# Routing of thirty batches in turns inside the last three attention rounds, and of two batches inside the gathered attention

### Which function is being tuned?

```python
def route(x, routing_token, num_tokens):
    s = jnp.einsum('bnd,rd->brn', x, routing_token).reshape(x.shape[0], x.shape[1])
    logk = jnp.log(min(num_tokens * 9/8, n))
    def body(ab, _):
        a, bb = ab
        a = EPS * (logk - logsumexp((s + bb) / EPS))
        bb = -relu(s + a)
        return ((a, bb), None)
    (a, bb), _ = jax.lax.scan(body, (0, -s), None, length=50)
    scores = jnp.exp((s + a + bb) / EPS)
    sel_scores, sel_idx = jax.lax.top_k(scores, num_tokens)
...
x = _layernorm(x + attention(x))
light = local_attn(_ln(x, ln_w, ln_b), Wqkv, Wout_l)
sq, iq = route(x, rt_q, 128);  skv, ikv = route(x, rt_kv, 256)
heavy = heavy_attn(x[br, iq], x[br, ikv], skv, ...) * sq[..., None]
out = null_q everywhere, heavy at iq;  return _layernorm(x + out + light)
```

### Which lines change?

The iterations take another form: the exponential of the scores below a reference is taken once per block of ten iterations, and an iteration inside a block is a single VectorE instruction, the sum of minima of these values and a scalar, scaled by 1/k, whose result is the next scalar. A logarithm comes at the end of a block only. The whole routing is cut into 125 turns: 54 for the iterations, 1 for the keys, 64 for the selection (one MAX8 or one MATCH_REPLACE8 each), 6 for the slots. For the first 30 batches (still 64 rows, those of the last two batches zeroed) the turns go into rounds p = 30 (19 turns), p = 31 (64 turns, one a step) and p = 32 (42 turns, steps 0 to 41). The last two batches are routed on their own, again with 125 turns over 64 rows, six turns to a round of the heavy attention in its rounds 1 to 21; the results are copied by two added tiles in the round after. The weights of the heavy attention are loaded and split in round 32, into buffers of the attention rounds. Between the two parts stays a short block with the transposes, the load of the last two batches' scores and constants. Work tiles share the storage of earlier ones.

```diff
-ROUTE_FROM = 24
-
-
-def turns(step):
-
-    first, last = (max(0, (at_ - ROUTE_FROM) * ITERS // (64 - ROUTE_FROM)) for at_ in (step, step + 1))
-    return range(first, last)
+EARLY = NB - 2
+SPAN = 10
+BLOCKS = 5
+TURNS = ITERS - 1 + BLOCKS
+HALVES = 2 * (NKV // 8)
+ALL_TURNS = TURNS + 1 + HALVES + 6
+LATE_STEPS = (0, 1, 4, 5, 6, 7)
+
+
+def turns(has, step):
+
+    if "route" in has:
+        return range((step - 27) // 2, (step - 27) // 2 + 1) if step >= 27 and step % 2 else range(0)
+    if "top" in has:
+        return range(19 + step, 20 + step)
+    if "slots" in has:
+        return range(83 + step, min(84 + step, ALL_TURNS))
+    return range(0)
+
+
+def late_turns(p, has, step):
+
+    if "turn" not in has or step not in LATE_STEPS:
+        return range(0)
+    first = len(LATE_STEPS) * (p - 1) + LATE_STEPS.index(step)
+    return range(first, min(first + 1, ALL_TURNS))
...
+        s_r, low, junk_r, score = xT_s[0][0:R, 0, :], xT_s[0][0:R, 1, :], xT_s[1][0:R, 0, :], xT_s[1][0:R, 1, :]
+        one = junk_r
+        key, gt, eq = (w[0:R, :, :].rearrange("p c e -> p (c e)") for w in (w_q, w_k, w_v))
+        vx_flat = [vx[n][:, :, :, :].rearrange("p t h d -> p (t h d)") for n in range(2)]
+        work = tuple(vx_flat[0][0:R, n * S:(n + 1) * S] for n in range(2))
+        mask, slot, cum, inv, chosen = work[0], work[0], work[1], eq, gt
...
+        def route_turn(dve, link, g, j):
+
+            b, t = divmod(j, SPAN + 1)
+            if j < TURNS and t == 0:
+                if b == 0:
+                    dve.wait_ge(r_in, 32 * (g + 1))
+                    if g:
+                        dve.wait_ge(r_score, g)
+                    link(nc.vector.reduce_max(smax[:, :], s_r, AX.X))
+                    from_ = na1
+                else:
+                    dve.wait_ge(r_l, BLOCKS * g + b)
+                    link(nc.vector.tensor_tensor(na[:, :], ref[:, :], ln[:, :], ALU.add))
+                    from_ = na
+                link(nc.vector.tensor_tensor(ref[:, :], from_[:, :], smax[:, :], ALU.min))
+                nc.vector.tensor_scalar(over[:, :], from_[:, :], ref[:, 0:1], 20.0, ALU.subtract, ALU.min).then_inc(r_low, 1)
+                nc.vector.tensor_scalar(low, s_r, ref[:, 0:1], 20.0, ALU.subtract, ALU.min).then_inc(r_low, 1)
+            elif j < TURNS:
+                i = SPAN * b + t - 1
+                if t == 1:
+                    dve.wait_ge(r_e, 2 * (BLOCKS * g + b + 1))
+                else:
+                    dve.wait_ge(r_c, (ITERS - 1) * g + i)
+                nc.vector.scalar_tensor_tensor(out=junk_r, in0=low, scalar=cc[:, (t - 1) % 2:(t - 1) % 2 + 1],
+                                               in1=invk[:, 0:1].broadcast_to([R, S]), op0=ALU.min, op1=ALU.mult,
+                                               accum_out=cc[:, t % 2:t % 2 + 1]).then_inc(r_c, 1)
+            elif j == TURNS:
+                dve.wait_ge(r_l, BLOCKS * (g + 1))
+                link(nc.vector.tensor_tensor(na[:, :], ref[:, :], ln[:, :], ALU.add))
+                link(nc.vector.tensor_scalar(low, s_r, na[:, 0:1], 0.0, ALU.subtract, ALU.min))
+                dve.sem_inc(r_key, 1)
+                link(nc.vector.scalar_tensor_tensor(out=key, in0=low, scalar=-2.98e-8, in1=low, op0=ALU.is_lt, op1=ALU.mult))
+                link(nc.vector.tensor_scalar(work[0], key, LOWEST, None, ALU.max))
+                link(nc.vector.tensor_copy(key, work[0]))
+            elif j <= TURNS + HALVES:
+                h = j - TURNS - 1
+                n = h // 2 % 2
+                if h:
+                    dve.wait_ge(r_top, HALVES * g + h)
+                if h == 2 * (NQ // 8):
+                    link(nc.vector.tensor_copy(thr[0:NB, :], top[0:NB, 1, 7:8]))
+                if h % 2 == 0:
+                    nc.vector.max(top[:, n, :], work[n]).then_inc(r_top, 1)
+                else:
+                    nc.vector.match_replace(work[1 - n], top[:, n, :], work[n], NEG).then_inc(r_top, 1)
+            else:
+                part = j - TURNS - 1 - HALVES
+                if part == 0:
+                    dve.wait_ge(r_top, HALVES * (g + 1))
+                    link(nc.vector.tensor_copy(thr[NB:R, :], top[NB:R, 1, 7:8]))
+                    link(nc.vector.memset(one, 1.0))
+                    link(nc.vector.tensor_scalar(gt, key, thr[:, 0:1], None, ALU.is_gt))
+                elif part == 1:
+                    link(nc.vector.tensor_scalar(eq, key, thr[:, 0:1], None, ALU.is_equal))
+                    link(nc.vector.reduce_sum(cnt[:, :], gt, AX.X))
+                elif part == 2:
+                    link(nc.vector.tensor_tensor_scan(cum, one, eq, 0.0, ALU.mult, ALU.add))
+                    link(nc.vector.tensor_tensor(room[:, :], kk[:, :], cnt[:, :], ALU.subtract))
+                elif part == 3:
+                    link(nc.vector.scalar_tensor_tensor(out=mask, in0=cum, scalar=room[:, 0:1], in1=eq, op0=ALU.is_le, op1=ALU.mult))
+                    link(nc.vector.tensor_tensor(eq, mask, gt, ALU.add))
+                elif part == 4:
+                    link(nc.vector.tensor_tensor_scan(cum, one, eq, 0.0, ALU.mult, ALU.add))
+                    link(nc.vector.tensor_tensor(gt, cum, eq, ALU.mult))
+                else:
+                    if g:
+                        dve.wait_ge(r_end, 16)
+                    nc.vector.tensor_scalar(slot, gt, -1.0, None, ALU.add).then_inc(r_slot, 1)
+                    dve.wait_ge(r_score, g + 1)
+                    link(nc.vector.tensor_scalar(inv, score, -1.0, 1.0, ALU.mult, ALU.add))
+                    nc.vector.tensor_tensor(chosen, inv, score, ALU.add).then_inc(r_slot, 1)
+
+        def route_turn_act(act, g, j):
+
+            b, t = divmod(j, SPAN + 1)
+            if j < TURNS and t == 0:
+                act.wait_ge(r_low, 2 * (BLOCKS * g + b + 1))
+                nc.scalar.activation(low, low, ACT.Exp).then_inc(r_e, 1)
+                nc.scalar.activation(cc[:, 0:1], over[:, :], ACT.Exp).then_inc(r_e, 1)
+            elif j < TURNS and (t == SPAN or j == TURNS - 1):
+                act.wait_ge(r_c, (ITERS - 1) * g + min(SPAN * (b + 1), ITERS - 1))
+                nc.scalar.activation(ln[:, :], cc[:, t % 2:t % 2 + 1], ACT.Ln).then_inc(r_l, 1)
+            elif j == TURNS:
+                act.wait_ge(r_key, g + 1)
+                nc.scalar.activation(score, low, ACT.Exp).then_inc(r_score, 1)
...
+                            if "slots" in has:
+                                sp.wait_ge(s_s2, 32 * curs)
+                                sp.wait_ge(s_pv, 16 * curs)
+                                for to, from_ in zip([whq] + w_in, (h_q, h_k, h_v, h_out_w)):
+                                    sp.dma_start(to, from_.rearrange("(c p) e -> p c e", p=P)).then_inc(h_w, 16)
+                                sp.dma_start(null_col[:, :, 0:1], null_k.rearrange("(m h) (d a) -> (h d) m a", h=2, a=1),
+                                             allow_slow_non_contiguous=True).then_inc(h_w, 16)
+                                sp.dma_start(nv_b[:, :, 0:D2], null_v.rearrange("(a h) d -> a h d", a=1).broadcast_to([P, H2, D2])).then_inc(h_w, 16)
+                                sp.dma_start(nq_b, null_q.rearrange("(a e) -> a e", a=1).broadcast_to([P, E])).then_inc(h_w, 16)
+                            if "tail" in has and "prev" not in has:
+                                sp.wait_ge(r_slot, 1)
+                                sp.dma_start(slot_d, slot).then_inc(r_end, 16)
...
+                                sp.wait_ge(r_zero, 1)
                                 for r in range(2):
-                                    sp.dma_start(s_r[r * NB:(r + 1) * NB, :],
-                                                 route_d[:, r * T:(r + 1) * T, :].rearrange("b t s -> b (t s)")).then_inc(r_in, 16)
+                                    sp.dma_start(s_r[r * NB:r * NB + EARLY, :],
+                                                 route_d[0:EARLY, r * T:(r + 1) * T, :].rearrange("b t s -> b (t s)")).then_inc(r_in, 16)
                             if "prev" in has:
...
+                            if "slots" in has:
+                                for n, (from_, to) in enumerate(zip(w_in, (whk, whv, who))):
+                                    pool.wait_ge(h_whi, n + 1)
+                                    nc.gpsimd.tensor_tensor(to[:, LO, :, :], from_, to[:, HI, :, :], ALU.subtract)
...
-                                    if "route" in has:
-                                        for i in turns(4 * m + k):
-                                            balance(i)
+                                    if "slots" in has and (m, k) in ((2, 2), (3, 2), (4, 0)):
+                                        n = ((2, 2), (3, 2), (4, 0)).index((m, k))
+                                        act.wait_ge(h_w, 16 * 7)
+                                        nc.scalar.activation((whk, whv, who)[n][:, HI, :, :], w_in[n], ACT.Copy).then_inc(h_whi, 1)
```

(146 more changed lines are left out.)

134 lines of the change are left out of this document (10 added, 124 removed), and 2 rows, old and new, of the table HEAVY_TILES.

### What did one profiled run look like?

One profiled execution on the slowest core, in us unless ns is written; L12 is line 12 of the kernel. 1 busy time (PEld: TensorE's weight loads), 2 busy tenths in 40 slices (PEclk: granted clock), 3 DMA queues, 4 the chain that ended last, 5 costly groups with the idle time before them and its releaser, 6 DMA issues. The chain is left out here.

```text
span 4763.8 us, 76928 instructions
## 1 busy us (share of the span) xinstructions
PE 4317.6 (91%) x27192; PEld 2655.4 (56%) x27192; DVE 3185.0 (67%) x6303; ACT 2464.9 (52%) x5279; POOL 1297.2 (27%) x1367
## 2 busy tenths in 40 slices
PE   3799999999999999999999999999998439999998
PEld 1255555555555555555555555555555328888887
DVE  3567766676677766666776667777763566666666
ACT  0355555555555555555555555555555514444443
POOL 1022222222222222222222222222221113443433
PEclk8899999999999999999999999999999669999998
DMA  3222222122221222222222222222100011222221
GB/s 107 81 63 72 72 72 63 63 63 69 70 70 63 63 63 68 74 63 63 70 70 77 63 63 63 70 70 70 59 22 23 6 58 47 78 71 71 78 63 63
DMA packets 192662, 307.38 MB, mean 65 GB/s; under 512 B 40416, under 2 KB 80288, under 8 KB 192288
## 3 DMA queue, kind: packets, MB, share of 16 engines
q1 hardware_dynamic: 192288, 302.48, 20.2%
HBM read 182.52 MB, written 117.70 MB: 63 GB/s over the span
## 5 line engine op out<-in xcount | busy, mean ns | idle before, releaser
L693 DVE TENSOR_REDUCE nmax<-PS 128x2 f32<-128x1024 f32 x1024 | 1252.6, 1223 | 563.2 <-PE PS L950 563.0
L584 ACT ACTIVATE probs<-PS 128x1024 f32<-128x1024 f32 x1024 | 1048.1, 1024 | 663.8 <-PE PS L937 663.2
L531 POOL TENSOR_TENSOR pl_own<-pl_own,recl 128x768 f32<-128x768 f32 x192 | 281.6, 1467 | 1103.7 <-DVE recl L757 1103.7
L804 PE MATMUL PS<-probs,vx 128*17 128x512 f32 x4096 | 541.3, 600 | 0.0
L937 PE MATMUL PS<-qs,ks 50*128 50x512 f32 x2048 | 514.7, 498 | 15.9 <-ACT probs L584 13.0
L950 PE MATMUL PS<-ks,qs 48*128 48x512 f32 x2048 | 442.8, 428 | 65.7 <-DVE nmax L693 47.7
L563 ACT ACTIVATE pl_own<-PS,nml 128x256 f32<-128x256 f32 (+1 forms) x768 | 336.6, 449 | 116.7 <-DVE nml L702 59.8
L937 PEld LDWEIGHTS PS<-qs,ks 50*128 50x128 f32 x2048 | 193.0, 183 | 323.0 <-issue 233.1
L1249 ACT ACTIVATE ph<-PS,nmh 128x257 f32<-128x257 f32 x256 | 118.3, 475 | 314.0 <-DVE nmh L1280 314.0
L950 PEld LDWEIGHTS PS<-ks,qs 48*128 48x128 f32 x2048 | 197.8, 189 | 140.7 <-DVE nmax L693 100.1
L901 PEld LDWEIGHTS PS<-ident,pl_own 128*128 128x128 f32 x1344 | 141.7, 142 | 233.9 <-ACT xn L563 94.6
(11 more groups left out here) (232 smaller groups left out, 8924.8 us busy)
## 6 DMA issues: line engine op xcount, KB each, us to landing
parts_d<-parts SPq DMA_DIRECT2D x256, 256.0 KB, 2.0
qs<-parts_d SPq DMA_DIRECT2D x768, 64.0 KB, 2.2
ks<-parts_d SPq DMA_DIRECT2D x768, 64.0 KB, 2.2
xT_s<-in_xT_dram SPq DMA_DIRECT2D x32, 512.0 KB, 3.8
xn<-in_x_dram SPq DMA_DIRECT2D x32, 512.0 KB, 4.0
norm_d<-xn SPq DMA_DIRECT2D x32, 512.0 KB, 2.6
light_d<-x SPq DMA_DIRECT2D x32, 512.0 KB, 3.5
norm<-norm_d SPq DMA_DIRECT2D x32, 512.0 KB, 5.0
```

What stands on the lines that cost most here:

```text
L531: nc.gpsimd.tensor_tensor(wide, wide, recl[:, h, 0:3].rearrange("p (j a) -> p j a", a=1) .broadcast_to([P, 3, 2 * P]), ALU.mult).then_inc( ...
L584: nc.scalar.activation(probs[:, 2 * (n % 3):2 * (n % 3) + 2, :], PS[:, 2:4, :], ACT.Exp).then_inc(s_p, 1)
L693: nc.vector.reduce_max(top[:, u // 2 % 4, u % 2, :], PS[:, 0:2, :], AX.X, negate=True).then_inc(s_max, 1)
L804: ins = nc.tensor.matmul(PS[32 * r:32 * r + W1, PV_BANK, :], vx[par][:, t, 4 * hg + r, :], probs[:, 2 * ((32 * curs + 2 * m + r // 2) % 3) ...
```

### How long did it take before?

| what | value |
|---|---|
| median of the three times | 4773.85 us |
| profiled execution: its own time, its span | 4765.55 us, 4763.8 us |
| busy over the span: PE, DVE, ACT, POOL | 91%, 67%, 52%, 27% |
| mean granted clock of TensorE | 0.968 |
| exponentials of the 50 iterations (L571): first and last start | 3716.7 us, 3830.0 us |
| block behind the rounds: first instruction of VectorE (L1051), copy of the scores (L1091) | 3840.87 us, 3901.83 us |

### What was predicted before the run?

TensorE was taken to bound most of the kernel (95 us busy of 100 in heavy rounds); savings of 60 and 49 us less costs of 10, 8 and 12 gave minus 79 us, 4695 us, range 4662 to 4735.

### What happened to the run time?

Change in run time: -0.34%.

The changed kernel takes 4756.76 us (median of 20 runs, 4742.64 to 4768.33) against 4772.89 us before: ratio 0.9966, 95% interval 0.9957 to 0.9974. It is faster by 16 us where 79 were forecast.

The account below looks back on a forecast made before the run.

Parts of the forecast that it names:

- the routing of the last two batches inside the heavy attention: Heavy attention: 125 turns at 0.7 us, near 4 us a round on VectorE, 0.6 us showing in each of 21: plus 12 us.
- the part up to the heavy attention: Everything before the heavy attention: minus 60 and minus 49 us saved, plus 10 and plus 8 us of costs.
- The selection block: Between the attention parts: of 61 us, 12 stay for last two batches loaded, transposes and constants: minus 49 us.
- The last attention round: 113 us of iterations shrink to 50: minus 60 us; 24 turns of 0.7 us and a weights wait: plus 10.
- The two attention rounds before it: Two rounds before the last attention round: about 80 turns on a VectorE that serves TensorE in order, plus 8 us.
- VectorE's wait of 30.5 us for the logarithm: Last attention round: VectorE waits 30.5 of 40 us for ScalarE's logarithm; the change takes most of this chain away.
- The forecast of the other side: VectorE's order bounds heavy rounds, all 4 us showing 21 times: 84 us, total 4789 us; slower had chance 0.03.
- 30 us more in the attention rounds: Part of the slower case: 30 us added in the attention rounds, beside 84 and 10 us, against 109 saved.

### Why was the prediction wrong?

The forecast was 79 us faster, and the kernel became 16 us faster. One term of the sum was mis-sized, and it is the main cause: the routing of the last two batches inside the heavy attention was taken to cost 0.6 us in each of 21 rounds, 12 us in all. It costs 71.6 us of the time: with those 125 turns left out (and the two tiles that copy their results) the kernel took 4685.2 us instead of 4756.8. A heavy round, the work on one batch of the gathered attention, took 25.9 us before. In the traces the affected 22 rounds grew by 77.6 us, 3.7 us for each of the 21 with turns.

**What the change removes was forecast nearly rightly in sum.** The forecast took 91 us net from the part up to the heavy attention. Its first load now starts 92.0 us earlier (3810.77 instead of 3902.74 us), and by the medians the kernel without those 125 turns is 88 us faster than the kernel before (4685.2 against 4772.9). The parts are rougher, and their errors partly cancel. The selection block shrank by 60 us instead of 49: its constants and loads take 2 us, where 12 were left for them. The last attention round lost 56 us where 50 were forecast (60 less 10). The two attention rounds before it took 16 us more instead of 8 (114.2 and 107.6 us between the starts of their residual additions, 105.6 and 99.9 before); the room for turns was read where VectorE was busy 18 us of 50, but in the first of the two it was busy about 70 of 106. The changed kernel's trace is already 7.4 us late at such an addition further ahead (3380.6 instead of 3373.2 us), before anything is changed, as rounds of 112.0 us come out at 113.7 now and then; so single terms here are good to some 10 us only. And VectorE's wait of 30.5 us for the logarithm was set beside a stretch of 40 us, but it is that of all 49 iterations, over 113 us.

**Why 0.6 us a round was wrong.** It was set by VectorE's spare time, 69 us busy of 100 with 4 us a round to add, and no row gave the 0.6 itself. VectorE did have the room, being 76% busy over the changed rounds. But its queue is served in order, and a short reduction in it (the maximum of a head's scores) feeds ScalarE's exponential, which feeds TensorE. Four things were found, three of them with a cost of their own:

- Standing in the order. With all 125 late turns replaced by one MAX8 of 0.68 us each, the kernel took 30.7 us more than without turns: 1.4 us a round for 4 us of VectorE work. In a round of the changed kernel that holds only turns of the selection, TensorE waits 2.2 us instead of 0.9 for ScalarE's exponential, and ScalarE 12.9 instead of 10.0 us for the maximum.
- Being held by GpSimd. The sum of minima, with two inputs in SBUF, takes 0.73 us alone and up to 2.93 us when GpSimd's tensor_tensor or cast over 128x1024 runs; the holds make 14 us over the 49 sums. With MAX8, never held, in place of these sums the rounds took 17.0 us less, and the time fell by 14 us. A few of the 17 us come from MAX8 being shorter.
- The turns of keys and slots. Seven turns have several instructions, among them two scans of 1.2 us and, in the keys' turn, a tensor_scalar that GpSimd held for 2.67 instead of 0.48 us. The last five of them put 27.4 us of VectorE work into round 21 where a selection round has 21.1; that round took 35.8 us. One MAX8 in place of each, with the two added tiles left out, took 17.0 us out of the four rounds that they touch, 13.4 us out of all rounds and 13 us off the time. The forecast priced all turns at 0.7 us.
- The exchange with ScalarE. Without the late exponentials and logarithms the rounds of one trace were 14.4 us shorter; the time fell by 6 us, within its uncertainty. The sums of minima were also held for 7.3 us less in that trace, so half of the 14.4 us may belong to the second cause. This one is not shown.

The first three make 30 + 17 + 13 = 60 us of the 77.6 us of rounds. They are no clean division: each was measured in other surroundings, and each edit also moved turns against GpSimd's work. The rest stays open.

**Half of the loss is slower matmuls.** The rounds ran at a granted clock of 1.00 before and at 0.84 to 0.98 in the changed stages. By TensorE's busy time (583.15 instead of 544.11 us for the same work) 39 of the 77.6 us are slower matmuls and the other 39 are waiting. With no turns the clock is back at 1.00 and the busy time at 544.04. The Trainium skill, page "TensorE: Matmul & The Clock Gate", Part 1, says that the clock is granted at full or at half only; by that, 0.92 over the nine rounds with iterations is a mixture of 2.4 and 1.2 GHz. The traces agree: they show 1.00 in all heavy rounds before and 0.50 from 3860 to 3880 us there, where TensorE had nothing to do. No run held the clock up with the waits in place, so how far the clock is cause and not only consequence stays open.

**Placement could not be read off GpSimd's schedule.** The turn that stood with GpSimd's subtraction was put one step later, and the next one too. This made the kernel slower (4765.1 us): the holding fell only from 13.9 to 7.7 us, other turns meeting GpSimd instead, and the selection rounds, never held, went from 27.6 to 29.2 us each. Of these 14 us over nine rounds 11.7 are slower matmuls, at a mean clock of 0.92 instead of 0.98, and 2.3 are waiting. Why the clock fell there is not shown.

The forecast of the other side had VectorE's order as the bound of the heavy rounds, with all 4 us of added work showing in each. It was given a chance of 0.03 for slower. The rounds came out near that, at 3.7 us, but in part by luck: with 4 us of plain MAX8 a round only 1.4 us showed, and the rest came from holds, long turns and what stays open, which it did not name. Its 30 us more in the attention rounds came out at 16, and the kernel became faster, not slower as it said.

### What carries over to other kernels?

Spare time of an engine that works in order is not a price. What an inserted instruction costs depends on the short instruction behind it that the bounding engine waits for: here 30 us for 58 us of added VectorE busy time with MAX8 alone, and 78 us for 102 with the real turns. For work to be hidden beside a TensorE-bound loop, look at whether its instructions are of a kind that GpSimd's work holds (here sums of minima, tensor_scalar and copies were, MAX8 and MATCH_REPLACE8 were not), at the longest turn and not the mean, and at the granted clock behind it. And compare the sizes: hiding the routing of two batches cost 72 us here, more than the 61 us that the selection of all 32, without its iterations, had cost in the open.

### What did the runs show of the hardware?

Some of VectorE's instructions were held until a GpSimd instruction ended, and not just slowed: a sum of minima (two SBUF inputs) started at 4012.14 us with GpSimd at work until 4014.29 and ended at 4014.82, which is 0.53 us behind, in a form that takes 0.73 us alone. Instructions with one tensor input were held too: a tensor_scalar over 64x512 took 2.67 instead of 0.48 us, and in the kernel without the late exponentials a copy of this shape took 2.45 instead of 0.42 us. MAX8 and MATCH_REPLACE8 over the same 64x512, with one tensor input, never took more than 0.69 us in the heavy rounds. It goes the other way as well: GpSimd's cast over 128x1024, 1.04 us alone, took 1.58 us when a sum had started 0.05 us before it.

```profile
4073.91 0.73 DVE L343 SCALAR_TENSOR_TENSOR xT_s<-xT_s,cc,invk 64x512 f32<-64x512 f32 x1
4073.96 1.58 POOL L1275 CAST qs<-probs 128x1024 fp32r<-128x1024 f32 x1 [1.09 <-DMA probs<-norm_d]
```

The Trainium skill, page "SBUF — State Buffer", section "SBUF: two separate sides", describes this as an exclusive lock on a port pair that VectorE and GpSimd share, taken by whichever starts first for its whole instruction, and on VectorE's side by instructions in a 2-port mode or with two SBUF inputs. By that the trace agrees for the sums of minima and the cast.

Added waits of TensorE spread over a round went with a lower granted clock, but their amount alone did not decide it. In rounds 1 to 9 of the changed kernel TensorE stood 2.0 us a round longer than before, the clock was 0.92, and matmul work of 24.8 us a round took 27.0. In rounds 11 to 15, all with six turns of the selection, it stood 1.4 us longer and the clock stayed at 1.00; in rounds 16 to 18, with the same turns, it was 0.94. With one MAX8 in place of every turn, TensorE stood only 0.5 to 0.9 us longer, and in 9 of the 21 rounds the clock was 0.94.
